# First attention of an image transformer: two images at a time over 128 partitions, keys masked by head parity

**Trace summary.** How to read it: one execution, slowest core, us unless ns; L and a number is a source line. 1 busy time by engine, 2 the same in 40 slices (tenths; PEclk the granted TensorE clock), 3 DMA queues, 4 the chain that set the end, 5 groups by cost and what they waited for, 6 DMA issues and landing times.

```text
span 337.3 us, 5944 instructions
## 1 busy us (share of the span) xinstructions
PE 296.4 (88%) x2208; PEld 238.4 (71%) x2208; DVE 155.0 (46%) x362; ACT 135.1 (40%) x347; POOL 74.7 (22%) x97
## 2 busy tenths in 40 slices
PE   5989598899899899999878899789999999999910
PEld 3768594455699787887554556478889999999910
DVE  0139929776557451357488775457511111111100
ACT  1156101555543366786323555432114333333300
POOL 0003400121000001210121110000273877732251
PEclk9999879999989999999979999985559999999985
DMA  7993000000000499200000000001043999933200
GB/s 220 290 244 76 0 0 2 1 2 0 3 0 2 172 430 424 99 1 2 0 0 3 2 0 0 2 9 57 11 146 92 266 308 285 308 87 48 23 0 0
DMA packets 12932, 30.47 MB, mean 90 GB/s; under 512 B 4131, under 2 KB 9421, under 8 KB 10861
## 3 DMA queue, kind: packets, MB, share of 16 engines
q1 hardware_dynamic: 8541, 17.38, 15.7%
q0 software_dynamic: 4368, 12.78, 13.5%
HBM read 28.01 MB, written 3.30 MB: 93 GB/s over the span
## 4 chain that ended last, share of the span: by engine, by line
PE 68%; DVE 16%; issue 5%; DMA 4%; ACT 4%; POOL 0%; DVEq 0%; SPq 0%; POOLq 0%; ACTq 0%
PE ps L1232 27%; PE ps L1709 8%; PE ps L1694 6%; PE ps L1698 4%; PE ps L1401 4%; DMA out_tokens<-xg,row_out 3%; DVE hl L936 3%; PE ps L1320 3%; DVE kbd L835 2%; DVE rowmax L857 2%; PE ps L1340 2%; PE ps L1519 2%; PE ps L1675 2%; PE ps L1493 2%; PE ps L1508 1%
## 5 line engine op out<-in xcount | busy, mean ns | idle before, releaser
L798 ACT ACTIVATE hT<-ps,slot 128x128 f32<-128x128 f32 x96 | 26.5, 375 | 48.1 <-PE ps L1698 48.1
L1709 PE MATMUL ps<-slot,hT 128*128 128x192 f32 x192 | 33.8, 327 | 0.0
L1709 PEld LDWEIGHTS ps<-slot,hT 128*128 128x128 f32 x192 | 30.8, 190 | 0.1
L508 POOL DMA_INDIRECT xg<-x_rows,row_in x16 | 16.7, 1045 | 41.2 <-DVE which L1193 36.6
L1694 PE MATMUL ps<-xT,slot 128*128 128x128 f32 x192 | 25.5, 285 | 0.2 <-DVE xT L1210 0.2
L1694 PEld LDWEIGHTS ps<-xT,slot 128*128 128x128 f32 x192 | 24.6, 200 | 0.7 <-issue 0.6
L1320 PE MATMUL ps<-kbd,q_img 96*64 96x384 f32 (+3 forms) x64 | 23.9, 495 | 1.2 <-POOL q_img L473 0.6
L1210 DVE COPY xT<-ps 128x256 f32<-128x256 f32 x16 | 6.8, 424 | 39.1 <-PE ps L1675 39.1
L527 POOL DMA_INDIRECT out_tokens<-xg,row_out x12 | 19.0, 1582 | 23.9 <-DMA out_tokens<-xg,row_out 14.0
L1216 DVE TENSOR_SCALAR xg<-ps,which 128x192 f32<-128x192 f32 x16 | 6.7, 418 | 26.9 <-PE ps L1709 26.9
L1232 PE MATMUL ps<-hh,ff2h 128*96 128x256 f32 x48 | 15.1, 315 | 3.5 <-DVE hl L936 3.5
(11 more groups left out here) (203 smaller groups left out, 632.2 us busy)
## 6 DMA issues: line engine op xcount, KB each, us to landing
slot<-in_experts SPq DMA_DIRECT2D x8, 1156.0 KB, 13.9
patches<-in_patches SPq DMA_DIRECT2D x6, 256.0 KB, 4.9
ff_w<-in_ff_w SPq DMA_DIRECT2D x2, 576.0 KB, 9.9
patch_w<-in_patch_w SPq DMA_DIRECT2D x3, 192.0 KB, 4.3
x_rows<-xrow SPq DMA_DIRECT2D x2, 208.0 KB
aside<-kvbd SPq DMA_DIRECT2D x1, 390.0 KB
out_tokens<-brow SPq DMA_DIRECT2D x1, 390.0 KB
out_tokens<-aside POOLq DMA_DIRECT2D x1, 390.0 KB, 5.2
```

The costliest lines, as they stand in the source:

```text
L798: nc.scalar.activation(hT[j % 2][:, m], ps[:, 2 * (j % 2) + m % 2, m // 2 * SLOTS:(m // 2 + 1) * SLOTS], ACT.Gelu, bias=slot[w][:, B1 + m: ...
L1709: last = nc.tensor.matmul(ps[0:SLOTS, 4 + j % 2, 0:D], hT[j % 2][:, m], w[:, W2 + m * D:W2 + (m + 1) * D], start=m == 0, stop=m == FC - 1)
```

**Old kernel.**

| What | Value |
|---|---|
| median of 3 runs | 339.63 us (337.98 to 339.71) |
| the profiled execution | 339.12 us |
| its span in the profile | 337.3 us |
| TensorE matmul busy | 296.4 us (88%) |
| VectorE busy | 155.0 us (46%) |
| ScalarE busy | 135.1 us (40%) |
| GpSimd busy | 74.7 us (22%) |
| key evictions `kbd`, both attentions | 8 of 1822 ns |
| score maxima, both attentions | 16 of 951 ns |
| exponentials, both attentions | 16 of 851 ns |

**Reference program.**

```python
def sparse_attn(y):
    qkv = (y @ qkv_w + qkv_b).reshape(B, nW, WIN, 3, NH, dh)
    q, k, v = (qkv[:, :, :, 0], qkv[:, :, :, 1], qkv[:, :, :, 2])
    scores = jnp.einsum('bwqhd,bwkhd->bwhqk', q, k) * dh ** (-0.5)
    a = jax.nn.softmax(scores, axis=-1)
    o = jnp.einsum('bwhqk,bwkhd->bwqhd', a, v).reshape(B, N, D)
    return o @ proj_w + proj_b
identity = x
x = ff(x)
x = sparse_attn(x) + identity
x = ff(x) + x
```

**Change tried.** The eight images become four pairs; a pair's 64 + 64 query tokens fill 128 partitions. `kbd2` holds the keys twice (even heads, odd heads), and each score product reads 32 rows, which hold two heads, so that 32 rows of queries against 128 columns give both heads' scores of one image: 12 products of 32x64 by 32x128 for a pair. Six 128x128 transposes put even and odd heads over each other; `vpair` holds each head pair's values padded with zeros, so that one product over 128 rows weighs two heads. Values are made for four images at once, in two column halves. The steps are written out without loops, GpSimd's copies for this attention are gone, and GpSimd fills `vpair` with zeros and ones first. Scores take PSUM banks 0 to 2 and have one buffer. The tokenizer's first projection moves to banks 5 and 6. The other attentions are as before.

```diff
-        headmask = own("headmask", [CH, HQ])
+        headmask = own("headmask", [CH, HQ + 2])
+        vpair = tok_place("vpair", [128, IMAGES, HEADS // 2, 2 * PAD])
+        kbd2 = place("kbd2", [CH, KC, 2, ALL], at_u + 4 * FC * ALL)
+        prob2 = place("prob2", [128, HEADS, PATCHES], at_u)
...
# GpSimd
+            for e in range(2):
+                own_rows, mine, other = slice(64 * e, 64 * (e + 1)), PAD * e, PAD * (1 - e)
+                nc.gpsimd.memset(vpair[own_rows, :, :, other:other + PAD], 0.0)
+                nc.gpsimd.memset(vpair[own_rows, :, :, mine + HD:mine + PAD], 1.0).then_inc(vpair_set, 1)
...
-            copies(PATCHES, q_half, qS, ffo, s_ready, v_ready, 0, lambda: pool.wait_ge(q_taken, GROUPS * KC))
...
# ScalarE: attention(0, PATCHES) becomes
+                exp(0)
+                take_pt(0)
+                for n in range(1, PAIRS):
+                    exp(n)
+                    reciprocal(n - 1)
+                    take_pt(n)
+                reciprocal(PAIRS - 1)
...
# VectorE: take_k(0, ...) and attention(0, ...) become
+            take_k_pairs(range(3))
+            pair_max(0)
+            take_k_pairs([3])
+            pair_centre(0)
+            dve.wait_ge(loaded["tok_v_bias"], 16 * 2)
+            dve.wait_ge(vpair_set, 2)
+            dve.wait_ge(consts_set, 3)
+            pair_values(0)
+            pair_max(1)
+            pair_centre(1)
+            pair_sums(0)
+            pair_values(1)
+            pair_normalise(0)
+            pair_max(2)
+            pair_centre(2)
+            pair_sums(1)
+            pair_normalise(1)
+            pair_max(3)
+            pair_centre(3)
+            pair_sums(2)
+            take_tok_proj(0, 0)
+            pair_normalise(2)
+            take_tok_proj(0, 1)
+            pair_sums(3)
+            pair_normalise(3)
...
# TensorE
+            def pair_scores(n):
+                pe.wait_ge(q_taken, KC if n < 2 else GROUPS * KC)
+                pe.wait_ge(k_taken, KC if n < 2 else GROUPS * KC)
+                if n:
+                    pe.wait_ge(sub_done, 2 * n)
+                for c in range(KC):
+                    for j in range(2):
+                        for i in range(3):
+                            rows = slice(32 * i, 32 * (i + 1))
+                            last = nc.tensor.matmul(
+                                ps[64 * j:64 * (j + 1), i, c * 128:(c + 1) * 128].rearrange("p (e t) -> p e t", e=2),
+                                qS[rows, c, image(2 * n + j)], kbd2[rows, c, :, image(2 * n + j)],
+                                start=True, stop=True)
+                last.then_inc(s_ready, 2)
...
-            attention(0, 0, PATCHES, "tok")
+            queries_keys(0, "tok", PATCHES, ffo, range(KC))
+            pe.wait_ge(ff2_taken, 4)
+            queries_keys(0, "tok", PATCHES, ffo, [KC])
+            pair_scores(0)
+            queries_keys(0, "tok", PATCHES, ffo, [KC + 1])
+            pair_values(0)
+            pair_scores(1)
+            pair_transposes(0)
+            pair_values(1)
+            pair_weigh(0)
+            pair_scores(2)
+            pair_transposes(1)
+            pair_weigh(1)
+            pair_scores(3)
+            pair_transposes(2)
+            pe.wait_ge(o_done, GI)
+            pe.wait_ge(v_taken, 8)
+            project(0, "tok", PATCHES, 0, 0)
+            project(0, "tok", PATCHES, 0, 1)
+            pair_weigh(2)
+            pair_transposes(3)
+            pair_weigh(3)
```

More of the change, by code:

```diff
@@ L105, in build_tower @@
         w_gate = own("w_gate", [128, WT, EXPERTS])
-        v_bias = {blk: own(f"{blk}_v_bias", [TOKENS, HEADS, HD]) for blk in ("tok", "ffn")}
+        v_bias = {"tok": own("tok_v_bias", [128, HEADS // 2, HD]), "ffn": own("ffn_v_bias", [TOKENS, HEADS, HD])}
         eps_col = own("eps_col", [CH, 1])
@@ L163, in build_tower @@
         xl = tok_place("xl", [CH, KC, ALL], F32R)
+        vpair = tok_place("vpair", [128, IMAGES, HEADS // 2, 2 * PAD])
+        den2 = tok_place("den2", [128, HC, 2 * PATCHES])
+        rowmax2 = tok_place("rowmax2", [128, 3, 4])
+        assert tok_off[0] <= at_w + EXPERTS * slot_bytes
         for blk in ("perf", "ffn"):
@@ L183, in build_tower @@
         probT = place("probT", [TOKENS, HEADS, TOKENS], at_u + 6272)
+        prob2 = place("prob2", [128, HEADS, PATCHES], at_u)
+        eprob2 = place("eprob2", [128, HEADS, PATCHES], at_u + 3136)
+        probT2 = place("probT2", [128, HEADS // 2, 2 * PATCHES], at_u + 6272)
         fq = place("fq", [128, HC, ALL], at_u + 4 * FC * ALL)
@@ L311, in build_tower @@
         consts_set = sem("consts_set")
+        vpair_set = sem("vpair_set")
         ln_mean = sem("ln_mean")
@@ L420, in proj_bank @@
         def proj_bank(p, g, m):
-            return (0, 2, 4, 6, 0, 4)[GROUPS * p + g] + m
+            return (5, 2, 4, 6, 0, 4)[GROUPS * p + g] + m
+        PAIRS, PAIR_PT, PAIR_V = IMAGES // 2, 3, 5
         PATCH0, FF1_0, Q0, K0, PT0, VB, OB = 4, 4, 4, 6, 4, 6, 7
@@ L442, in _ @@
                 sp.dma_start(dst[:], dram[name]).then_inc(loaded[name], 16)
[L443 to L446, removed]
+                if name == "tok_wv":
+                    for e in range(2):
+                        sp.dma_start(v_bias["tok"][64 * e:64 * (e + 1)], dram["tok_v_bias"][e].partition_broadcast(64)
+                                     ).then_inc(loaded["tok_v_bias"], 16)
+                if name == "ffn_wv":
+                    sp.dma_start(v_bias["ffn"][:], dram["ffn_v_bias"].partition_broadcast(TOKENS)
+                                 ).then_inc(loaded["ffn_v_bias"], 16)
             sp.wait_ge(consts_set, 3)
@@ L480, in copies @@
                     one(b)
+            for e in range(2):
+                own_rows, mine, other = slice(64 * e, 64 * (e + 1)), PAD * e, PAD * (1 - e)
+                nc.gpsimd.memset(vpair[own_rows, :, :, other:other + PAD], 0.0)
+                nc.gpsimd.memset(vpair[own_rows, :, :, mine + HD:mine + PAD], 1.0).then_inc(vpair_set, 1)
+            pool.wait_ge(vpair_set, 2)
             pool.wait_ge(ffw2_hi, 1)
@@ L487, in _ @@
             q_half = q_img[0:CH, 0:KC, :]
-            pool.wait_ge(q_taken, KC)
-            copies(PATCHES, q_half, qS, ffo, s_ready, v_ready, 0, lambda: pool.wait_ge(q_taken, GROUPS * KC))
             pool.wait_ge(f_done, 2 * HC)
@@ L629, in attention, with pair_attention, exp, take_pt @@
                 reciprocal(IMAGES - 1)
+            def pair_attention():
+                def exp(n):
+                    act.wait_ge(sub_done, 2 * n + 2)
+                    if n:
+                        act.wait_ge(pt_ready, 2 * n)
+                    nc.scalar.activation(eprob2[:], prob2[:], ACT.Exp, scale=SCALE).then_inc(exp_done, 2)
+                def take_pt(n):
+                    act.wait_ge(pt_ready, 2 * n + 2)
+                    for k in range(2):
+                        last = nc.scalar.copy(probT2[:, 3 * k:3 * k + 3],
+                                              ps[:, PAIR_PT + k, 0:3 * 128].rearrange("p (u t) -> p u t", t=128))
+                    last.then_inc(pt_taken, 2)
+                def reciprocal(n):
+                    act.wait_ge(den_ready, 2 * n + 2)
+                    nc.scalar.activation(den2[:], den2[:], ACT.Ln).then_inc(den_log, 2)
+                    act.wait_ge(den_log, 2 * n + 2)
+                    nc.scalar.activation(den2[:], den2[:], ACT.Exp, scale=-1.0).then_inc(rden_ready, 2)
+                exp(0)
[5 more added lines that the diff above has]
+                reciprocal(PAIRS - 1)
             def exp_and_log():
@@ L654, in _ @@
             take_q(0, PATCHES, "tok_q_b", range(GROUPS * KC))
-            attention(0, PATCHES)
+            pair_attention()
             gelus(1, 0)
@@ L838, in take_k, with take_k_pairs @@
                         vec(bias, c),
-                        headmask[:].unsqueeze(2).to_broadcast([CH, HQ, GI * T]),
+                        headmask[:, 0:HQ].unsqueeze(2).to_broadcast([CH, HQ, GI * T]),
+                        ALU.add, ALU.mult).then_inc(k_taken, 1)
+            def take_k_pairs(tiles):
+                for t in tiles:
+                    g, c = divmod(t, KC)
+                    dve.wait_ge(k_ready, t + 1)
+                    nc.vector.scalar_tensor_tensor(
+                        kbd2[:, c, :, cols(g, PATCHES)],
+                        ps[0:CH, K0 + t % 2, 0:GI * PATCHES].unsqueeze(1).to_broadcast([CH, 2, GI * PATCHES]),
+                        vec("tok_k_b", c),
+                        headmask[:, HQ:HQ + 2].unsqueeze(2).to_broadcast([CH, 2, GI * PATCHES]),
@@ L840, in take_k, with pair_scores, pair_max, pair_centre @@
                         ALU.add, ALU.mult).then_inc(k_taken, 1)
             shuffle = [HD + i % HD for i in range(PAD)]
+            def pair_scores():
+                return ps[:, 0:3, 0:4 * PATCHES].rearrange("p r (x t) -> p r x t", t=PATCHES)
+            def pair_max(n):
+                dve.wait_ge(s_ready, 2 * n + 2)
```

(103 more changed lines are left out.)

**Outcome.** The changed kernel takes 327.67 us (median of 4 runs, 321.78 to 329.42) where the kernel before takes 339.44 us (4 runs, 337.98 to 339.71). The profiled execution took 329.09 us, 10.0 us less in its span than the one before.

What follows compares the result with a forecast made beforehand. A ring of short dependent steps, not one engine, was taken to bound the first attention. Savings of 3.6, 7.5 and some 3 us made 14 us, less 2 us for TensorE waiting: 327.5 us, range 322 to 333 us.

Steps and rivals of the forecast that it cites:

- The whole: Whole kernel: 327.5 us forecast, 14 us saved in all less 2 us taken back; faster by over 0.5% given 0.94.
- The head: First attention's start: with three key evictions 1.1 us shorter each, the first maximum comes about 3.6 us earlier.
- The passes: VectorE and ScalarE passes over scores halve, as 128x768 should cost what 64x768 does, 0.96 us on VectorE.
- The 384-wide steps: First attention's steps over outputs, widened from 192 to 384: estimated at 0.57 us, from 370 ns at 192.
- The rounds: First attention: a pair takes near 5.1 us where two images took 7.6 us; three save 7.5 us.
- The tail: End of the first attention: without the last single image it saves some 3 us more.
- the ring: First attention: short dependent steps, not one engine, bind it; two images cost 7.6 us, including 1.45 us TensorE score instructions.
- The score products: Slower case: 32-row products strictly sequential and TensorE at 1.2 GHz throughout, kernel about 345 us; slower given 0.03.
- The clock: TensorE waits more, so its granted clock falls: 2 us of the saving taken back.

**Why the prediction came out right, and where it was wrong.**

The main cause of the gain: two images now go through the first attention at once, and that halves the work of a round on TensorE as well as on VectorE and ScalarE. A round is the time from the score maximum of one pair of images to that of the next; in the steady rounds TensorE was busy for 6.8 to 7.1 us before and for 3.1 to 3.8 us after, VectorE for 5.5 us and then for 2.9 to 4.0 us. The stage, from the first key eviction to the second feed-forward, fell from 40.9 to 27.7 us, by 13.1 us. Put back one at a time in the changed kernel, TensorE's work of a pair (by repeating products) cost the stage 6.3 us, the split passes of VectorE and ScalarE 4.9 us, and the long key writes 3.2 us, some 1.4 us of this by TensorE's lower clock behind them. The three add up to 14.4 us, a little over the whole, since they are not independent of each other. Written out loops and missing copies, tried alone in the old kernel, were worth 0.6 us; in the changed kernel they weren't tried.

These prices hold within the stage and not for whole times. With the passes split the kernel took 328.00 us and with TensorE's work put back 330.68 us, against 327.67 us as changed. In their traces the part behind the stage took 242.5 and 245.3 us, at a mean granted clock of 0.93 and 0.91, where the changed kernel's took 248.5 us at 0.90.

Point by point:

- *The whole.* Forecast was 327.5 us, measured 327.67 us. The sum of 14 us for the stage came to 13.1 us. That the two agree to 0.2 us is luck: four runs of the changed kernel lie between 321.78 and 329.42 us, and the misses below cancel in part.
- *The head.* Three key evictions 1.1 us shorter each were to bring the first maximum 3.6 us earlier (three times 1.1 us is 3.3 us). Evictions of 512 elements took 0.75 us instead of 1.82 us, and first eviction to first maximum took 4.11 instead of 7.40 us: 3.3 us. The number held, but only about half by the reason given. With the long key writes put back alone this time was 5.67 us. So 1.7 us came from the order, in which the first maximum no longer waits for the fourth eviction, and 1.6 us from the shorter writes; VectorE now waits 0.91 and 0.98 us for TensorE's key products between them.
- *The passes.* VectorE's 128x768 maximum was to cost what 64x768 cost, and did: 952 ns. The 384-wide steps were put at 0.57 us; the shuffle took 0.586 us and the normalisation 0.56 us.
- *The rounds.* A pair was put at 5.1 us (maximum, subtraction, shuffle, normalisation, two reciprocal steps, and 0.9 us for hand-overs and TensorE); the three rounds took 5.52, 4.90 and 4.52 us, 4.98 us on average. But three rounds were to save 7.5 us and saved 5.5 us: the old kernel's first round took 5.24 us, not 7.6 us, as its first two images' scores were made ahead. The tail was put at 3 us and gave 4.3 us (last maximum to the second feed-forward, 13.0 us before, 8.7 us after). The two misses cancel in part. The chain of a round isn't quite the one summed either. In the changed kernel's last round it is maximum, subtraction, exponential, the two reciprocal steps and normalisation, some 4.3 of 4.52 us; the exponential, which the sum did not name, takes 0.84 us of it, and the shuffle runs beside it:

```profile
65.57 0.95 DVE L905 TENSOR_REDUCE rowmax<-ps 128x12 f32<-128x768 f32 x1
...
66.60 0.96 DVE L911 TENSOR_TENSOR prob<-ps,rowmax 128x768 f32<-128x768 f32 x1
...
67.49 0.58 DVE L930 STREAM_SHUFFLE den<-ps 128x384 f32<-128x384 f32 x1
67.64 0.84 ACT L652 ACTIVATE eprob<-prob 128x768 f32<-128x768 f32 x1 [1.91 <-issue]
...
68.39 0.51 ACT L663 ACTIVATE den<-den 128x384 f32<-128x384 f32 x1
...
68.99 0.52 ACT L665 ACTIVATE den<-den 128x384 f32<-128x384 f32 x1
69.62 0.56 DVE L934 TENSOR_TENSOR oT<-ps,den 128x384 f32<-128x384 f32 x1 [1.55 <-ACT den L665]
70.09 0.94 DVE L905 TENSOR_REDUCE rowmax<-ps 128x12 f32<-128x768 f32 x1
```

- *What bound the ring: the step that failed.* The prediction saw a ring of short steps bound by no single engine, and derived the gain from the passes of VectorE and ScalarE; of TensorE in the old round it named only 1.45 us of score products. The ring does run over all three engines, but in the old kernel's chain of waits three more TensorE steps stand before those scores, the value products, the weighing and the transposes, and with them TensorE is 3.54 us of a round of 7.62 us:

```profile
66.53 0.83 PE ps L1232 x4
67.37 0.47 PE ps L1356 x24
67.84 0.79 PE ps L1340 x12
```

In two old rounds of 7.6 us TensorE was busy for 6.8 and 7.1 us. With only the passes put back to their old number the changed kernel's rounds took 6.5 us and the stage kept 8.2 of its 13.1 us; with only TensorE's work put back, rounds were 7.6 and 7.4 us, and 5.2 us in the one without value products. The forecast number survived because a chain of VectorE and ScalarE steps is indeed what is left once TensorE's part has halved too, and the round was summed from that chain.
- *The score products.* The strongest way to a slower kernel was 32-row products that run one after another. A pair's 24 instructions took 0.68 us together, at 280 ns each: they overlap. The form that this replaced is not much dearer once images come in pairs, since 96-row products of two images overlap as well (eight in 1.46 us, where four for one image took 1.45 us). What it costs the stage no run shows by itself: together with the long key writes it cost 0.7 us more than these alone, but TensorE's lower clock fell on different products in the two. The prediction priced that case at 345 us, from 50 us of TensorE work in the stage; 50 us in place of 40.9 us would give some 349 us.
- *The clock.* 2 us were taken back because TensorE would wait more. The granted clock fell at the end of the stage, and the second feed-forward began on the lower level, as these windows of the changed kernel show (length, busy PE, PEld, DVE, ACT, POOL, then clock):

```profile
78.00:82.00 4.00, 3.61 (x29) 3.50 (x24) 1.58 (x5) 2.37 (x4) 0.00 (x0) 0.58 0.01 2
82.00:86.00 4.00, 4.00 (x14) 3.02 (x14) 0.46 (x2) 1.28 (x3) 0.00 (x0) 0.56 0.00 0
```

From the start of that feed-forward to the eviction of the second half's projection passed 6.8 us, where it took 5.2 us before: 1.6 us given back, near the 2 us. A second loss of 1.7 us was not forecast: over the last attention's end and its projections the changed kernel took 11.6 us with 0.83 of the clock, the kernel before 9.9 us with the full clock.

The profiled spans differ by 10.0 us and not 13.1 us. The ledger: 13.1 us from the stage, less 1.2 us in which this execution's first loads came later, less 1.6 us and 1.7 us on the lower clock, and about 1.4 us back over the routing, the experts and the last stores. The later loads are not the change's doing: six other kernels, five of them with pairs of images, began their first product at 4.05 to 4.44 us against 5.36 us here.

What stays open is whether the second loss belongs to the change. The 11.6 us stood in four traces with pairs of images (the changed kernel as it is, with GpSimd's fills of the value tile held back, with long key writes, with old keys and scores), the 9.9 us in two others with pairs (passes split, TensorE's work put back) and in both of the old stage. None of the edits touches that place. It wasn't tried further. So it is open, too, how much of the stage's 13.1 us stays in the whole time. The kernel that only holds the fills back has a stage of 27.6 us and was 0.9794 of the old kernel's time, with an interval of 0.9672 to 0.9915; for the changed kernel the ratio was 0.9559, from two runs.

**What to carry to other kernels.**

When a stage handles items of 64 rows, look at TensorE's busy time within a round before giving the gain to the engines with the long passes: here TensorE was busy for 91% of a round and VectorE for 73%, and putting more rows on the partitions relieved all three at once. To price the parts of such a change, put them back one at a time and read a stretch between two fixed instructions, because whole times of one kernel scattered by as much as the part sought. Compare the clock of the stretches as well: with the long key writes put back about 1.4 of 3.2 us were TensorE at its lower clock, and not the longer writes themselves. And count the rounds that the old kernel really has: its first, 5.24 us, was already shorter than the steady one of 7.6 us.

**What the runs showed of the hardware that was not expected.**

- fp32 products of 96x64 against 384 columns ran two at a time when they wrote to different halves of the output partitions: eight in 1.46 us, against four in 1.45 us. At a granted clock of 0.57 the same eight took 2.75 us.
- The 32-row products gained from being issued in a longer row: 24 instructions took 0.68 us, 96 of them 1.99 us, so about 0.44 us for each further 24.
- A stage that became shorter left TensorE waiting, and the stretch behind it paid: the granted clock was 0.50 to 0.58 right after the attention, with TensorE busy for 2.01 of 4 us just before. The Trainium skill, "TensorE: Matmul & The Clock Gate", Part 1, says that a gate sets the clock by how busy the array has lately been; the windows agree. In these windows of the changed kernel with GpSimd's fills held back (length, busy PE, PEld, DVE, ACT, POOL, then clock) the waits come first, then the low clock, then the recovery:

```profile
74.00:78.00 4.00, 2.01 (x29) 1.91 (x30) 3.01 (x8) 1.79 (x5) 0.00 (x0) 0.83 0.00 0
78.00:82.00 4.00, 4.00 (x18) 3.71 (x18) 0.56 (x1) 3.30 (x6) 0.00 (x0) 0.50 0.01 2
82.00:86.00 4.00, 4.00 (x21) 3.14 (x21) 2.12 (x6) 0.33 (x1) 0.00 (x0) 0.81 0.00 0
```
